# Four sides of 16 graphs for the routed tokens in place of three, with the windows of the expert tiles and the place of the gathers moved

### What does this kernel compute?

```python
def reference(x, adj, ...):
    x = x + _L0_gnn_ref(_layernorm(x), adj, ...)
    x = x + _L0_ffn_ref(_layernorm(x), ...)
    x = x + _L1_gnn_ref(_layernorm(x), adj, ...)
    x = x + _L1_ffn_ref(_layernorm(x), ...)
    x = x + _L2_gnn_ref(_layernorm(x), adj, ...)
    x = x + _L2_ffn_ref(_layernorm(x), ...)
    x = x + _L3_gnn_ref(_layernorm(x), adj, ...)
    x = x + _L3_ffn_ref(_layernorm(x), ...)
    return x

def _L2_ffn_ref(x, Wg, bg, W1, b1, W2, b2):
    ...
    topk_scores, topk_idx = jax.lax.top_k(gate_scores, K)
    topk_probs = jax.nn.softmax(topk_scores, axis=-1)
    combine = jnp.sum(topk_probs[..., None] * jax.nn.one_hot(topk_idx, E, dtype=x.dtype), axis=-2)
    ...
    for e in range(E):
        h = jax.nn.relu(jnp.einsum('bsd,hd->bsh', x, W1[e]) + b1[e])
        y = jnp.einsum('bsh,dh->bsd', h, W2[e]) + b2[e]
        out = out + combine[..., e:e + 1] * y
    return out
```

### Which lines change?

The eight halves of a layer fall into four sides of two halves (16 graphs) in place of three of two, three and three. Each side has 40 tiles at top 2 and 24 at top 1, so a layer has 160 or 96, and all four 576. `WINDOWS` gives each side's tiles their stretch of slots. With sides of two halves the plans come at slots 3.6, 5.6, 7.6 and 9.6 of a layer, where they came at 3.6, 6.6 and 9.6. `gather_pool` of a half in the later layers stands at 0.85 slots ahead of the half in place of 0.5, and the masks, which stood ahead of it at 0.65, follow it at 0.3. `FINISH` holds the last step of the eight halves, gather and addition after the last layer's experts; its last entry ends at slot 36.55 in place of 37.3. `RELOAD` is the slot of a layer at which the next layer's weights are loaded.

```diff
--- before.py
+++ after.py
@@ -43,7 +43,7 @@
 HID = [512, 512, 512, 256]
 TOPK = [2, 1, 2, 2]
 
-SIDE = [0, 0, 1, 1, 1, 2, 2, 2]
+SIDE = [0, 0, 1, 1, 2, 2, 3, 3]
 SIDES = max(SIDE) + 1
 FIRST = [SIDE.index(s) for s in range(SIDES)]
 LAST = [HALVES - 1 - SIDE[::-1].index(s) for s in range(SIDES)]
@@ -499,10 +499,12 @@
 
 
 
-WINDOWS = [[(4.35, 6.9), (7.35, 9.4), (10.35, 12.4)]] + [[(4.85, 6.9), (7.35, 9.4), (10.35, 12.4)]] * 2 + [[(4.85, 6.9), (7.35, 9.2), (10.3, 12.2)]]
-RELOAD = 12.45
-
-FINISH = [(31.65, 32.0), (32.1, 32.9), (33.3, 33.6), (33.95, 34.25), (34.3, 34.6), (36.3, 36.6), (36.65, 36.95), (37.0, 37.3)]
+WINDOWS = [[(4.35, 6.3), (6.35, 8.3), (8.35, 10.3), (10.35, 12.25)]] + [[(4.5, 6.3), (6.35, 8.3), (8.35, 10.3), (10.35, 12.25)]] * 2 + \
+    [[(4.5, 6.3), (6.35, 8.3), (8.35, 9.8), (10.3, 11.9)]]
+RELOAD = 12.28
+GATHER = 0.85
+
+FINISH = [(31.05, 32.0), (31.5, 32.9), (32.4, 33.05), (33.0, 33.4), (33.95, 34.3), (34.25, 34.6), (35.95, 36.2), (36.3, 36.55)]
 
 
 def load_x(s, S, T, R):
@@ -1181,10 +1183,10 @@
 
     def pool(self, g):
         S, T, R = self.S, self.T, self.R
-        yield T.h - 0.65
+        yield T.h - GATHER
+        gather_pool(g, S, T, R)
+        yield T.h - 0.3
         self.masks(g)
-        yield T.h - 0.5
-        gather_pool(g, S, T, R)
         yield T.h - 0.2
         self.cleaned(g)
         yield T.h + 2.82
```

### Where does the old version spend its time?

One profiled execution on the slowest core, in us unless ns is written; L12 is line 12 of the kernel. 1 busy time (PEld: TensorE's weight loads), 2 busy tenths in 40 slices (PEclk: granted clock), 3 DMA queues, 4 the chain that ended last, 5 costly groups with the idle time before them and its releaser, 6 DMA issues. The chain is left out here.

```text
span 2162.0 us, 43161 instructions
## 1 busy us (share of the span) xinstructions
PE 1589.7 (74%) x12105; PEld 1464.6 (68%) x12129; DVE 1276.8 (59%) x5212; ACT 1169.9 (54%) x3524; POOL 1118.7 (52%) x1044
## 2 busy tenths in 40 slices
PE   4667877799749968889488696997599777870650
PEld 3556777688648857778487685897499676770650
DVE  5888664775635445757666566457466688551321
ACT  3545556566636655556365564675467575650430
POOL 2155342365565135663766766533662477646326
PEclk8778889899869988999699898999799898895785
DMA  6112211232233253332334523323332543443422
GB/s 195 49 40 89 79 59 54 75 118 84 84 98 89 73 168 97 104 95 77 93 96 133 160 88 102 114 87 92 94 115 85 152 127 97 138 131 95 127 84 83
DMA packets 257114, 217.37 MB, mean 101 GB/s; under 512 B 38633, under 2 KB 210290, under 8 KB 256882
## 3 DMA queue, kind: packets, MB, share of 16 engines
q1 hardware_dynamic: 216690, 134.86, 21.0%
q0 software_dynamic: 28672, 58.78, 9.0%
q10 hardware_dynamic: 11520, 20.98, 2.6%
HBM read 120.64 MB, written 93.85 MB: 99 GB/s over the span
## 5 line engine op out<-in xcount | busy, mean ns | idle before, releaser
L902 ACT ACTIVATE sb_x_hT<-hid,sb_wall 128x128 f32<-128x128 f32 x1872 | 543.7, 377 | 468.2 <-PE hid L856 464.4
L469 POOL DMA_INDIRECT routed_rows<-sb_send,sb_slot x448 | 468.0, 1045 | 406.6 <-DVE sb_slot L458 268.2
L486 POOL DMA_INDIRECT sb_yin<-expert_rows,sb_slot_y x448 | 448.8, 1002 | 334.1 <-DMA expert_rows<-sb_x_y 200.3
L868 PE MATMUL xy<-sb_wall,sb_x_hT 128*128 x3744 | 535.2, 284 | 56.1 <-ACT sb_x_hT L902 36.5
L856 PE MATMUL hid<-sb_x_xT,sb_x_w 128*128 128x128 f32 x3744 | 538.2, 286 | 38.5 <-DVE sb_x_w L928 28.2
L868 PEld LDWEIGHTS xy<-sb_wall,sb_x_hT 128*128 128x128 f32 x3744 | 474.7, 196 | 77.9 <-issue 76.2
L856 PEld LDWEIGHTS hid<-sb_x_xT,sb_x_w 128*128 128x128 f32 x3744 | 487.8, 201 | 49.2 <-ACT sb_x_xT L895 31.5
L928 DVE COPY sb_x_w<-sb_wall 128x512 f32 (+1 forms) x544 | 225.0, 418 | 443.0 <-PE hid L856 400.6
L846 PE MATMUL xy<-sb_const,sb_x_row 128*128 128x128 f32 x544 | 92.1, 297 | 149.8 <-DMA sb_x_row<-routed_rows 149.7
L935 DVE TENSOR_TENSOR sb_x_y<-xy,sb_b 128x128 f32<-128x128 f32 x544 | 120.6, 283 | 98.6 <-PE xy L868 97.5
L895 ACT ACTIVATE sb_x_xT<-xy 128x512 f32<-128x512 f32 x136 | 83.7, 615 | 171.8 <-PE xy L846 96.4
(11 more groups left out here) (246 smaller groups left out, 2561.2 us busy)
## 6 DMA issues: line engine op xcount, KB each, us to landing
sb_x_row<-routed_rows SPq DMA_DIRECT2D x544, 64.0 KB
expert_rows<-sb_x_y SPq DMA_DIRECT2D x136, 256.0 KB, 2.4
sb_adj<-adj SPq DMA_DIRECT2D x64, 256.0 KB, 3.5
residual<-sb_xw ACTq DMA_DIRECT2D x64, 256.0 KB, 2.0
sb_xin<-residual SPq DMA_DIRECT2D x64, 256.0 KB, 3.6
sb_wall<-F_w SPq DMA_DIRECT2D x48, 256.0 KB
routed_rows<-sb_pad SPq DMA_DIRECT2D x120, 64.0 KB, 1.7
routed_rows<-sb_send,sb_slot POOLq DMA_INDIRECT x448
```

The source lines that it names most:

```text
L469: g.indirect_dma_start(R.xbuf[T.side], bass.IndirectOffsetOnAxis(ap=R.slot[:, c, n:n + 1], axis=0), R.send[u][:, j, :], None).then_inc(S[f ...
L486: g.indirect_dma_start(y[:, j, c, :], None, R.ybuf[k % 2][T.side][0:TILES[k][T.side] * P, :], bass.IndirectOffsetOnAxis(ap=R.slot_y[:, c, ...
L868: last = pe.matmul(y, X.hT[n % 2][:, c * P:(c + 1) * P], R.wall[:, bass.ds(e * Y.WB + (Y.H + c * P), P)], start=(c == 0), stop=(c == Y.NC ...
L902: last = a.activation(X.hT[n % 2][:, cs], X.hid[n % 2][:, cs], func, bias=R.wall[:, bass.ds(e * Y.WB + (Y.WC + c), 1)])
```

### How fast was the old version?

| | before |
|---|---|
| time, median of 3 | 2164.83 us (2161.02 to 2168.41) |
| the profiled execution: its time, its span | 2163.8 us, 2162.0 us |
| TensorE matmul (PE) busy | 1589.7 us, 74% |
| VectorE (DVE) busy | 1276.8 us, 59% |
| ScalarE (ACT) busy | 1169.9 us, 54% |
| GpSimd (POOL) busy | 1118.7 us, 52% |
| mean granted TensorE clock | 0.869 |
| DMA moved | 217.37 MB, mean 101 GB/s |

### Faster or slower?

Slower: a run takes 4.1% more time than it did.

The changed kernel takes 2251.93 us (median of 4, 2249.14 to 2253.95) against 2162.93 us before: ratio 1.0408, 95% interval 1.0382 to 1.0434, 89 us slower. The profiled execution spans 2250.4 us.

A forecast was written before the change was run, and what follows sets the result against it. It took no engine to bound the kernel throughout, but waits between the sides where the change acts. Its terms, -39 - 65 + 30 = -74 us, gave 2090 us, range 2035 to 2160 us.

The forecast's parts named there:

- The end: After the last layer's routing: 16 fewer tiles give 19 us, 16 fewer gathers another 20 us, 39 us shorter.
- The gathers' waits: GpSimd's seven waits for stored tiles ahead of the end, 137 us: half, booked as 65 us, is saved.
- The added tiles: 48 more tiles outside the end cost 85 us of TensorE; a third, 30 us, is charged as added time.
- The strongest way to slower: Half chains and TensorE limit layers: waits cost nothing, 85 us tiles against 39 us, gathers delay sends; 2210 us, slower 0.11.

### Why was the prediction wrong?

The forecast was 2090 us, 74 us faster; the kernel got 89 us slower, 2251.93 us. The changed windows are the main cause: with other windows for the tiles, and the four sides, the 576 tiles and the gathers as in the change, the kernel takes 2151.15 us, 101 us less. In the sum of the prediction the windows have no term. Point by point:

**The end, predicted 39 us shorter: right.** It counted 16 fewer tiles at 1.18 us and 16 fewer gathers at 1.25 us behind the last routed half. From the last send to the end the traces show 174 us before and 134 us after, 40 us less.

**The gathers' waits, predicted worth 65 us: the first step that failed.** The argument took half of the 137 us that GpSimd stood for stored tiles ahead of the end as time of the path (half is 68 us; it booked 65). In the kernel before, TensorE was busy for 115 of these 137 us, so at most 22 us of them were its idle time. The waits did go (to 55.1 - 45.5 = 10 us), and TensorE's idle time ahead of the last send did not fall: it went from 467 to 479 us. GpSimd stood for the slots of the rows to send instead, 545.6 us in place of 268.2. The place of the gathers has no part in it: with the masks and gathers put back alone the kernel took 2248.03 us against 2251.93 us. Whether the shorter sides are worth something under better windows is not shown; with the dense ones the idle time is 417 us.

**The added tiles, predicted at 30 us: the second, a term mis-sized.** It worked out 85 us of TensorE and charged a third, in the belief that the rest would fall into gaps. The 85 us were close: up to the last send TensorE has 80 us more work for 48 more tiles. But with the changed windows none of it fell into gaps, as idle time rose by 12 us. The belief rested on one stretch (1900 to 2000 us) in which the last layer's routing ends. 32 idle tiles added to the kernel before cost 49 to 53 us, 1.5 to 1.7 us each, and took up 9 us of idle time; 32 tiles left out of the changed kernel gave 42 us, 1.3 us each.

**The strongest way to slower that it named came near.** It put all of the added tiles against the end and nothing on the gathers' waits, for 2210 us, with a chance of 0.11 for slower. Those two parts are what the traces show, 80 us against 40. It lacks the 37 us of low clock and the 12 us of idle time, and its other part, gathers that hold back the sends, does not show.

**What the prediction left out, and the main cause: the windows.** It counted tiles and waits and read the new windows only for whether a side is stored before its gathers. The windows of the change stretch a side's tiles until 0.05 slots ahead of the layer's next side (0.5 only ahead of the last layer's fourth side), which leaves hardly a stretch free of tiles between them; the kernel before has 0.45 and 0.95 slots there, and 1.1 ahead of the last side. With the starts as changed and the tiles packed denser alone, so that such stretches come back, the kernel takes 2164.59 us, the time of the kernel before. Two effects show in the traces of TensorE ahead of the last send:

- It stands longer. Idle time is 479 us with the changed windows and 417 us with dense and late ones. Its waits for routed rows fall from 94.5 to 14.7 us. At 11 of 16 sides of the changed kernel the first rows are loaded only behind the last store of the side ahead, and TensorE is already there. As every engine runs one stream in order, such a wait also holds the attention's matmuls behind it. These waits are no difference to the kernel before, though: it stood 97.1 us for routed rows, mostly behind the sends.
- It works more slowly. TensorE's clock fell to its low level (1.2 GHz) mostly behind gaps in its work: in the 5 us ahead of the changed kernel's 66 falls it had been busy for 55% of the time (median; 5 us is only the length of this look), and for 77% over the whole stretch up to the last send. With the changed windows 340 us of its busy time fell at the low level, with dense and late ones 268 us, before the change 267 us. Half of the difference, 36 to 37 us, is lost time. The Trainium skill, "TensorE: Matmul & The Clock Gate", in "HAM oscillation — how this bites in real kernels", describes a kernel whose TensorE waits for a DMA ahead of each piece of work and falls back to half rate each time. The traces agree in kind: 132 changes of level up to the last send after the change, 92 before. The mean clock of the whole span hides it (0.869 before, 0.871 after), because behind the last send the clock stands at the low level for 110 us before and for 86 us after.

Seen from the kernel before, the 89 us are +80 work of added tiles, +37 clock and +12 idle ahead of the last send, and -40 at the end. Seen from the changed kernel, dense and late windows remove 36 us of clock and 62 us of idle time.

**What stays open.** Starting the tiles later alone gave 84 us (2167.44 us), packing them denser alone 87 us (2164.59 us), both 101 us. So either removes most of the loss, and the two are not a sum. Idle time fell by about 60 us in all three, while the waits for rows fell to 34.6, 55.0 and 14.7 us; these waits are therefore not the whole of the idle part, and what the two steps have in common was not isolated. That the low clock causes its 37 us is worked out from the two levels; no run altered the clock alone. The kernel before was not run with later tiles, though it too stands 97.1 us for routed rows; part of the 101 us may therefore be a gain that the three sides would have as well, and what four sides are worth against three under equally good windows is not known. `FINISH` and `RELOAD` are the same in all runs with four sides, so their part is not separated.

### What carries over to other kernels?

Where engines run one woven stream in order, where the background work is placed can weigh more than how much of it there is: 101 us by placement here, about 50 us by 32 tiles. Leave slack between the end of one batch of background work and the start of the next, so that the next one's operands are loaded when an in-order engine reaches it, and do not thin the work out over the whole period. Time the placement by itself before crediting or blaming the rest of a change: here beginning half a slot later and packing denser each gave over 80 us. Before a wait of a half idle engine is booked as time, read what the busiest engine did during it: here TensorE was busy for 115 of 137 us. Then look where the waiting engine would wait next.

### What was not expected of the hardware?

At an almost unchanged mean clock of the span (0.869 and 0.871), TensorE's busy time at the low level went from 267 to 340 us up to the last send, and the same matmul of the up layer took a mean of 286 ns before, 295 ns after and 288 ns with dense windows. The clock has to be read where the engine works, not over the span.
